# Linear attention: two of four score banks moved, the next input transposed earlier, modulated input in two buffers

## The diff under test

`hT` gets a second buffer, and the loops of TensorE and ScalarE take two units a turn so that each body names its buffer. The next unit's input is transposed (`normed_T`) before the `wvg` products instead of after them, and its modulation waits for the `wvg` products of one unit earlier. The score tiles go to banks 3, 0, 6, 7 instead of 4 to 7; the first two wait for `qbd_ready` alone, the last two for `v_ready` and `sg_ready` as well. On VectorE `normed_output` stands ahead of `sg`, and `gate_min` behind the four masked copies of the scores (`att`). The state products, which go to banks 0 and 3, wait for the first two of these copies.

```diff
-        hT = sb("hT", [D, UN])
+        hT = [sb(f"hT{n}", [D, UN]) for n in range(2)]
+        AB = (3, 0, 6, 7)
 # ScalarE
-            def modulate(u):
+            def modulate(u, par):
                 wait(act, "xnT_ready", u)
-                wait(act, "vg_ready", u - 1)
+                wait(act, "vg_ready", u - 2)
...
-            with act.Fori(2, UNITS - 1) as u:
-                body(u)
-            body(UNITS - 1, last=True)
+            with act.Fori(1, UNITS // 2 - 1) as pair:
+                body(2 * pair, 0)
+                body(2 * pair + 1, 1)
+            body(UNITS - 2, 0)
+            body(UNITS - 1, 1, last=True)
 # VectorE
+                if not first:
+                    normed_output(u - 1)
                 wait(dve, "tanh_ready", u)
                 wait(dve, "og_ready", u - 1)
                 dve.scalar_tensor_tensor(out=sg[:, :, :], in0=tg[:, :, :], scalar=1.0, in1=PS[:, 4:8, DV:2 * DV],
                                          op0=ALU.add, op1=ALU.mult).then_inc(S["sg_ready"], 1)
+                for j in range(UT):
+                    wait(dve, "A_ready", u, j + 1)
+                    dve.tensor_tensor(att[:, j, :, :], PS[:, AB[j], :].rearrange("p (h t) -> p h t", h=GH),
+                                      chunk_causal[:, :].unsqueeze(1).broadcast_to([P, GH, P]), ALU.mult)\
+                       .then_inc(S["att_ready"], 1)
                 if not last:
                     gate_min(u + 1)
-                if not first:
-                    normed_output(u - 1)
-                for j in range(UT):
-                    wait(dve, "A_ready", u, j + 1)
-                    dve.tensor_tensor(att[:, j, :, :], PS[:, 4 + j, :].rearrange("p (h t) -> p h t", h=GH),
-                                      chunk_causal[:, :].unsqueeze(1).broadcast_to([P, GH, P]), ALU.mult)\
-                       .then_inc(S["att_ready"], 1)
 # TensorE
                 wait(pe, "H_step", u - 1)
-                pe.matmul(PS[:, 3, :], wk[:, :], hT[:, :], start=True, stop=True).then_inc(S["k_ready"], 1)
+                pe.matmul(PS[:, 3, :], wk[:, :], hT[par][:, :], start=True, stop=True).then_inc(S["k_ready"], 1)
+                if not last:
+                    normed_T(u + 1)
                 wait(pe, "og_ready", u - 1)
                 wait(pe, "oT_ready", u - 2)
                 for j in range(UT):
-                    pe.matmul(PS[:, 4 + j, :], hT[:, j * P:(j + 1) * P], wvg[:, :], start=True, stop=True)\
+                    pe.matmul(PS[:, 4 + j, :], hT[par][:, j * P:(j + 1) * P], wvg[:, :], start=True, stop=True)\
                       .then_inc(S["vg_ready"], 1)
                 if not last:
-                    normed_T(u + 1)
-                    gate_z(u + 1)
+                    gate_z(u + 1, 1 - par)
...
-                wait(pe, "v_ready", u)
-                wait(pe, "sg_ready", u)
                 wait(pe, "qbd_ready", u)
                 for j in range(UT):
-                    pe.matmul(PS[:, 4 + j, :], kg[:, j * P:(j + 1) * P], qg_bd[:, j, :, :].rearrange("p h t -> p (h t)"),
+                    if j == 2:
+                        wait(pe, "v_ready", u)
+                        wait(pe, "sg_ready", u)
+                    pe.matmul(PS[:, AB[j], :], kg[:, j * P:(j + 1) * P], qg_bd[:, j, :, :].rearrange("p h t -> p (h t)"),
                               start=True, stop=True).then_inc(S["A_ready"], 1)
 
                 wait(pe, "kHt_ready", u)
+                wait(pe, "att_ready", u, 2)
```

More of the change, by code:

```diff
@@ L267, in _ @@
             act.activation(cth[:, :], cT[:, :], ACT.Tanh, scale=0.5).then_inc(tanh_c, 1)
-            def modulate(u):
+            def modulate(u, par):
                 wait(act, "xnT_ready", u)
-                wait(act, "vg_ready", u - 1)
+                wait(act, "vg_ready", u - 2)
                 for i in range(UB):
                     b = u * UB + i
-                    act.activation(hT[:, i * T:(i + 1) * T], PS[:, 0, i * T:(i + 1) * T], ACT.Identity,
+                    act.activation(hT[par][:, i * T:(i + 1) * T], PS[:, 0, i * T:(i + 1) * T], ACT.Identity,
                                    scale=scaleT[:, bass.ds(b, 1)], bias=shiftT[:, bass.ds(b, 1)]).then_inc(S["hT_ready"], 1)
@@ L299, in output_T, with body @@
                                PS[:, 6:8, :].rearrange("p k n -> p (k n)"), ACT.Copy).then_inc(S["oT_ready"], 1)
-            def body(u, first=False, last=False):
+            def body(u, par, first=False, last=False):
                 decays(u)
                 if not last:
-                    modulate(u + 1)
+                    modulate(u + 1, 1 - par)
                 wait(act, "vg_ready", u)
@@ L322, in _ @@
             act.wait_ge(setup_v, 2)
-            modulate(0)
+            modulate(0, 0)
             gate_logs(0)
-            body(0, first=True)
-            body(1)
-            with act.Fori(2, UNITS - 1) as u:
-                body(u)
-            body(UNITS - 1, last=True)
+            body(0, 0, first=True)
+            body(1, 1)
+            with act.Fori(1, UNITS // 2 - 1) as pair:
[3 more added lines that the diff above has]
+            body(UNITS - 1, 1, last=True)
             output_T(UNITS - 1)
@@ L512, in normed_T, with gate_z @@
                 mm.then_inc(S["xnT_ready"], 1)
-            def gate_z(u):
+            def gate_z(u, par):
                 wait(pe, "hT_ready", u)
@@ L517, in gate_z @@
                 wait(pe, "g_min", u - 1)
-                pe.matmul(PS[:, 1, :], w12[:, :], hT[:, :], start=True, stop=True).then_inc(S["z_ready"], 1)
+                pe.matmul(PS[:, 1, :], w12[:, :], hT[par][:, :], start=True, stop=True).then_inc(S["z_ready"], 1)
             def output_T(u):
@@ L540, in output, with body @@
                 mm.then_inc(S["y_ready"], 1)
-            def body(u, first=False, last=False):
+            def body(u, par, first=False, last=False):
                 wait(pe, "kHt_ready", u - 1)
-                pe.matmul(PS[:, 2, :], wq[:, :], hT[:, :], start=True, stop=True).then_inc(S["q_ready"], 1)
+                pe.matmul(PS[:, 2, :], wq[:, :], hT[par][:, :], start=True, stop=True).then_inc(S["q_ready"], 1)
                 wait(pe, "H_step", u - 1)
-                pe.matmul(PS[:, 3, :], wk[:, :], hT[:, :], start=True, stop=True).then_inc(S["k_ready"], 1)
+                pe.matmul(PS[:, 3, :], wk[:, :], hT[par][:, :], start=True, stop=True).then_inc(S["k_ready"], 1)
+                if not last:
+                    normed_T(u + 1)
                 wait(pe, "og_ready", u - 1)
@@ L599, in _ @@
             normed_T(0)
[L600 to L605, removed]
+            gate_z(0, 0)
+            body(0, 0, first=True)
+            body(1, 1)
+            with pe.Fori(1, UNITS // 2 - 1) as pair:
+                body(2 * pair, 0)
+                body(2 * pair + 1, 1)
+            body(UNITS - 2, 0)
+            body(UNITS - 1, 1, last=True)
             output_T(UNITS - 1)
```

## The program it belongs to

```python
h = layernorm(x) * (1 + ca) + sa              # modulated input
q, k, v, g = h @ Wq, h @ Wk, h @ Wv, h @ Wg
b = cumsum_in_chunk(log_sigmoid(h @ gk_w1 @ gk_w2 + gk_b2) / 16)
# for each chunk of 64 tokens and each head, with the running state H:
qg, kg = q * exp(b) * scale, k * exp(-b)
A = (qg @ kg.T) * causal                      # scores
o = A @ v + qg @ H
H = exp(b_last) * H + (k * exp(b_last - b)).T @ v
# after it:
o = o / rms(o) * g_norm_w * silu(g)
x = x + ga * (o @ Wo)
# then attention and a mixture of experts, which the change leaves alone
```

## Where the time went without the edit

| what | value |
|---|---|
| time, median of 3 runs | 1375.21 us (1372.72 to 1375.29) |
| the profiled execution's own time | 1373.22 us |
| its span | 1371.0 us |
| busy over the span | PE 78%, DVE 71%, ACT 47%, POOL 48% |
| first and last `sq` (one each unit, L319) | start at 51.5 and 423.6 us |
| granted TensorE clock, 50 to 100 us | 0.83 |
| granted TensorE clock, 100 to 418 us, in four stretches | 1.00 in each |

### Its profile

The page is one execution under the profiler, slowest core; times in us unless marked ns, Lnnn a source line. Parts: engine busy times, 40 slices in busy tenths (PEclk is TensorE's granted clock), DMA queues, the critical chain, the costliest instruction groups (busy, mean ns, idle before and its releaser), DMA issues.

```text
span 1371.0 us, 34018 instructions
## 1 busy us (share of the span) xinstructions
PE 1076.1 (78%) x9664; PEld 770.8 (56%) x9664; DVE 969.5 (71%) x2464; ACT 642.8 (47%) x1553; POOL 658.1 (48%) x1056
## 2 busy tenths in 40 slices
PE   3778888888875378888888888888888873999950
PEld 1456455454644246565566656666566552999950
DVE  2858788777874478887887877887887733555547
ACT  2433444545341236566565656656556551444420
POOL 0522222122222547677677777777676553344420
PEclk9889999999997589999999999999999995999985
DMA  7100000000000354434434434434443401221138
GB/s 215 37 5 5 8 4 8 4 8 4 4 8 4 74 113 105 94 90 101 93 91 95 102 85 92 104 89 92 99 96 87 82 11 30 56 57 54 57 89 245
DMA packets 112770, 92.43 MB, mean 67 GB/s; under 512 B 12739, under 2 KB 104547, under 8 KB 109318
## 3 DMA queue, kind: packets, MB, share of 16 engines
q1 hardware_dynamic: 108358, 82.75, 25.6%
q0 software_dynamic: 4352, 8.96, 2.0%
HBM read 51.44 MB, written 39.44 MB: 66 GB/s over the span
## 4 chain that ended last, share of the span: by engine, by line
PE 18%; issue 14%; POOL 12%; DVE 8%; DMA 7%; ACT 6%; SPq 1%; POOLq 1%; ACTq 1%; DVEq 0%
PE PS L1745 5%; PE PS L1732 5%; ACT pexp L1138 4%; DMA qs<-negmax_dram 3%; POOL rt L1058 3%; POOL rows_dram L1105 2%; POOL pexp L1036 2%; PE PS L1742 1%; DVE nm L1278 1%; ACT parts L1150 1%; PE PS L1534 1%; DMA rt<-rowmod_dram 1%; DMA o_sb<-y_dram 1%; PE PS L1557 1%; PE PS L1521 1%
## 5 line engine op out<-in xcount | busy, mean ns | idle before, releaser
L1278 DVE TENSOR_REDUCE nm<-PS 128x2 f32<-128x512 f32 (+1 forms) x384 | 255.6, 684 | 76.5 <-PE PS L1574 43.4
L1138 ACT ACTIVATE pexp<-PS 128x512 f32<-128x512 f32 x384 | 214.0, 592 | 115.5 <-PE PS L1534 71.6
L1036 POOL TENSOR_SCALAR_AFFINE_SELECT pexp<-pexp 128x512 f32<-128x512 f32 x256 | 164.0, 641 | 111.3 <-ACT pexp L1138 110.4
L1121 POOL DMA_INDIRECT y_dram<-rt,to x68 | 66.7, 980 | 103.4 <-ACT rt L1237 80.5
L1557 PE MATMUL PS<-pexp,v 128*32 128x256 f32 (+1 forms) x2048 | 110.4, 333 | 1.3 <-ACT o_sb L1144 0.9
L1582 PE MATMUL PS<-ks,qs 128*128 128x256 bf16 x512 | 99.4, 277 | 0.0
L1534 PE MATMUL PS<-qs,ks 128*128 128x256 bf16 x512 | 83.0, 278 | 12.3 <-DMA qs<-negmax_dram 11.0
L1577 PE MATMUL PS<-above_sb,ident_b 128*128 128x256 bf16 x256 | 71.7, 280 | 23.8 <-DVE nm L1278 20.7
L221 POOL TENSOR_SCALAR ln_ve<-ln_mv 128x4 f32<-128x4 f32 x16 | 3.7, 230 | 168.5 <-DVE ln_mv L367 168.5
L564 PE MATMUL PS<-qg_bd,kg 128*128 128x512 f32 x128 | 59.1, 604 | 26.9 <-DVE sg L429 25.1
L1557 PEld LDWEIGHTS PS<-pexp,v 128*32 128x32 f32 x2048 | 53.8, 109 | 45.3 <-issue 19.2
(11 more groups left out here) (235 smaller groups left out, 2901.4 us busy)
## 6 DMA issues: line engine op xcount, KB each, us to landing
parts_dram<-parts SPq DMA_DIRECT2D x64, 192.0 KB, 2.1
qs<-parts_dram SPq DMA_DIRECT2D x32, 384.0 KB
ks<-parts_dram SPq DMA_DIRECT2D x32, 384.0 KB
parts_dram<-parts SPq DMA_DIRECT2D x64, 128.0 KB, 1.8
pexp<-rows_dram SPq DMA_DIRECT2D x68, 64.5 KB, 1.8
mod_bc<-rowmod_dram SPq DMA_DIRECT2D x32, 128.0 KB
parts_dram<-parts SPq DMA_DIRECT2D x64, 64.0 KB, 1.5
o_sb<-y_dram SPq DMA_DIRECT2D x16, 256.0 KB, 3.8
```

The costliest lines, as they stand in the source:

```text
L1036: pool.affine_select(out=buf, in_=buf, compare_op=ALU.is_ge, fill=0.0, base=0, pattern=[[0, 4], [1, P]], channel_multiplier=-1).then_inc(S ...
L1121: pool.indirect_dma_start(y_dram[:, :], bass.IndirectOffsetOnAxis(to[n.c % 4][:, 0:1], 0), ys[n.c % 4][:, :], None).then_inc(y_out[n.c % 4 ...
L1138: act.activation(pexp[:, hg % 2, x * 512:(x + 1) * 512], PS[:, PB[g % 2], :], ACT.Exp, scale=float(MD) ** -0.5).then_inc(S["prob_ready"], 1)
L1278: dve.tensor_reduce(to, PS[:, XB[g % 2], :].rearrange("p (h k) -> p h k", h=heads), AX.X, ALU.max, negate=True)\
```

## Forecast, written ahead of the run

In the linear attention one chain through the engines, none full, sets the unit's length. 1.45 + 1.75 - 0.1 = 3.1 us a unit, 40 us over 13, plus 4 at ends: 1375.2 - 44 = 1331 us, range 1322 to 1343.

## Timing with the edit

The edit saved 3.1% of the run time.

The changed kernel took 1331.36 us (median of 4 runs, 1330.52 to 1333.15) against 1373.97 us for the kernel before (1372.31 to 1375.29, 4 runs): a ratio of 0.9689 with a 95% interval from 0.9675 to 0.9703, or 42.6 us less. Its profiled execution took 1331.87 us, with a span of 1330.1 us.

What follows compares the result with a forecast made beforehand.

Steps and rivals of the forecast that it cites:

- The early transposes: Linear attention, from the `wvg` products to `v_sb`: with transposes and modulation moved ahead, `tg` and `sg` come 1.45 us earlier.
- Half the scores ahead of `sg`: Linear attention, end of `sg` to last `att` (4.67 us): two scores run before `sg`, saving 1.75 us a unit.
- VectorE's order: VectorE: `normed_output` falls into the 2.69 us wait for `tg`; `gate_min` takes 0.75 of 1.80 us spare before `og`.
- The charge of 0.1 us for the moved transposes: TensorE before `wvg`: the moved transposes nearly fit into 0.46 us of idle time, at a cost of 0.1 us.
- The first and last units: Linear attention, units outside the 13 steady ones: they should add about 4 us to the gain.
- The sum: Whole kernel: 3.1 us a unit, 40 us over 13 steady units, about 4 more at the ends, all reaching the end.
- The way to a slower kernel, a lower clock: TensorE, almost never idle, granted 0.83: period 25.0 us, time 1389 us; slower by over 0.2% had a chance of 0.02.

## Looking back

### Why the prediction was right

The kernel became 42.6 us faster (1373.97 to 1331.36 us), and the forecast was 1331. The main cause is that two links got shorter in the chain of waits that sets the length of a unit (`og`, the `wvg` products, `v_sb` and `tg`, `sg`, the scores, `att`, and TensorE's products up to the next `og`). The unit's period fell from 23.90 to 20.60 us, and 13 such units are 42.9 us. That 1331 was met to half a microsecond is partly luck: the forecast took 44 us off a first median of 1375.2, and the gain was 42.6 us, off 1373.97.

- **The early transposes: right.** The forecast was that `v_sb`, and with it `sg`, would come 1.45 us earlier, since the next input's transposes and modulation no longer stand between the `wvg` products and `v_sb`. `v_sb` came 1.56 us earlier after `og` and `sg` 1.46 us earlier. With the transposes put back alone a unit took 22.01 us and the kernel 1345.88 us, 14.5 more.
- **Half the scores ahead of `sg`: right, slightly low.** The forecast was 1.75 us; from `sg` to the end of the last `att` it was 1.85. With the scores put back in their old banks, and TensorE kept at work so that its clock stayed at 1.00, the kernel took 1358.22 us, 26.9 more. The two parts add up: 26.9 + 14.5 = 41.4 of 42.6 us.
- **VectorE's order: right in direction, but tighter than the forecast had it, and worth more than it told.** The forecast was that `normed_output` falls into VectorE's wait of 2.69 us for `tg`. But `tg` comes 1.5 us earlier now, and `normed_output` waits for `rrms` from GpSimd, which ends at 201.78 us; it runs from 201.81 to 203.04, and `tg` is done at 202.83. It fills the whole wait and holds `sg` back by 0.1 us (7.08 us after `og`, and 6.99 with VectorE's old order). So an earlier `tg` alone should bring no more here, which wasn't tried. `gate_min` behind `att` cut VectorE's wait ahead of `og` only from 1.80 to 1.14 us, so TensorE's tail stayed in charge, as forecast. But the forecast took the gain of the banks without saying that it hangs on this order: with the old order alone put back the kernel took 1347.11 us, 15.8 more.
- **The charge of 0.1 us for the moved transposes: not needed.** The `wvg` products begin 0.06 us after `og` ends, as before (0.05).
- **The first and last units: this step missed.** The forecast was another 4 us from them, and they brought 0.5. The last interval between two `sq` (there is one in each unit) fell by 1.6 us (22.19 to 20.60), but the first `sq` came 2.9 us later (51.52 to 54.38), of which the second interval won back 1.7. In the first unit the `wvg` products now stand behind the transposes of the second unit's input, which is normalized only at 35.2 us. These lines show it, first of the kernel before, then of the changed one:

```profile
28.51 3.60 PE L550 MATMUL PS<-wvg,hT 128*128 128x512 f32 x8
```

```profile
35.26 1.11 PE L514 MATMUL PS<-ident_sb,xn 128*128 128x128 f32 x4 [5.75 <-DVE xn L376]
...
36.17 5.38 PE L555 MATMUL PS<-wvg,hT 128*128 128x512 f32 x8
...
41.58 1.02 ACT L308 ACTIVATE v_sb<-PS 128x1024 f32<-128x1024 f32 x1 [4.15 <-PE PS L555]
```

So the products start at 36.17 us instead of 28.51, and behind TensorE's wait of 5.75 us they also run at a granted clock of 0.67 instead of 1.00 and take 5.38 us instead of 3.60. `v_sb` starts 3.9 us later (41.58 instead of 37.70); 1.8 us of these are what the products took longer.
- **The sum: near by luck.** Too much for the ends (3.5 us) and 0.2 us too little for each steady unit (2.6 us in all) cancelled to a large part. The forecast also had it that the whole gain reaches the end. In the two profiled executions the last `sq` came 43.4 us earlier and the span was 40.9 us shorter; the time from the last `sq` to the end, where the kernels do the same, was between 947.4 and 950.7 us in the seven profiles of this case, and what moves it stays open.
- **The way to a slower kernel, a lower clock: not in the steady units, but close by.** The clock stayed at 1.00 from 100 to 370 us, with TensorE busy for 20.00 of 20.60 us in a unit. The forecast had it that a busier TensorE might be granted less. The runs showed the opposite case: with the scores alone put back into their old banks, TensorE stood still for about 2.2 us ahead of them, the clock fell, and the kernel took 1382.26 us, more than before the change.

The two buffers of the modulated input bring nothing by themselves: the kernel before with them alone took 1375.07 us, a ratio of 1.0000 (0.9986 to 1.0014). Whether the early transposes could do with one buffer wasn't tried.

### What to carry to other kernels

In a loop where no engine is full, write down the one chain that closes the loop, and look on it for work that only stands in the queue, as the next unit's transposes did, and for several products that all wait for a release that half of them don't need. Then look at what the consumer does between its wait and those products, because here 15.8 us of the gain hung on the order of VectorE. When a link gets shorter, look which other wait has come level with it, as that of `normed_output` for `rrms` did with `tg`. Price the first turn by itself, as work moved ahead of a wait may there wait for data that later turns have long had.

### What the runs showed of the hardware that had not been expected

A small gain in one place can be lost to the clock in another. With the early transposes but without the moved scores, TensorE's two short waits of a unit (1.31 and 1.71 us in the kernel before, at a granted clock of 1.00) became one of 2.1 to 2.3 us. In 12 of 13 steady units the scores behind it then took 5.30 to 5.39 us instead of 3.67, at a granted clock of 0.56 in the window around their start, a mix of the two levels of 1.2 and 2.4 GHz. That cost 24.0 us in all, and two useless products of 0.9 us each in the wait won all of it back (1382.26 to 1358.22 us; the granted clock from 200 to 300 us rose from 0.93 to 1.00). But one unit with an idle time of 2.12 us kept its clock, others with the same lost it. In the last unit TensorE waits 2.89 us ahead of the scores: in the kernel before they then took 3.67 us, and in the kernel before with the two buffers alone 5.37. So these runs give no fixed bound.

The Trainium skill, page "TensorE: Matmul & The Clock Gate", Part 1, says that "the default state is throttled, and activity releases the throttle". The filled wait bears this out: more work gave a granted clock of 1.00 and a shorter time.
